# Last two images' experts: products halved in place by GpSimd, summed and turned by TensorE, 64-row expert products

**Trace summary.** How to read it: one execution, slowest core, us unless ns; L and a number is a source line. 1 busy time by engine, 2 the same in 40 slices (tenths; PEclk the granted TensorE clock), 3 DMA queues, 4 the chain that set the end, 5 groups by cost and what they waited for, 6 DMA issues and landing times.

```text
span 234.4 us, 2786 instructions
## 1 busy us (share of the span) xinstructions
PE 205.7 (88%) x987; PEld 102.5 (44%) x987; DVE 151.6 (65%) x364; ACT 109.6 (47%) x170; POOL 72.8 (31%) x88
## 2 busy tenths in 40 slices
PE   6899899989997889899799999999999996682494
PEld 1545343735342435445345443543533433261382
DVE  2789666578159546846886787486835467999070
ACT  3533545575954552685345337664546751110101
POOL 8140000070403000110213577003776300874940
PEclk9999999999999999999999999999999999998578
DMA  3770000000000000000000000100000200000022
GB/s 101 137 166 15 3 0 0 0 1 3 1 0 0 3 0 0 0 0 3 0 1 0 3 1 9 35 0 3 0 0 0 49 0 0 0 0 0 0 48 45
DMA packets 3341, 3.67 MB, mean 16 GB/s; under 512 B 2176, under 2 KB 2432, under 8 KB 3328
## 3 DMA queue, kind: packets, MB, share of 16 engines
q1 hardware_dynamic: 3328, 3.50, 6.9%
HBM read 2.45 MB, written 1.05 MB: 15 GB/s over the span
## 4 chain that ended last, share of the span: by engine, by line
PE 62%; DVE 22%; ACT 6%; POOL 3%; issue 3%; DMA 1%; SPq 1%; DVEq 0%; POOLq 0%
PE acc L498 24%; DVE rowmax L1064 7%; PE ring L559 6%; PE ring L491 5%; PE ring L560 5%; PE ring L473 4%; PE ring L601 3%; PE ring L602 2%; DVE prod L1205 2%; DVE qst L1056 2%; DVE stats L1097 1%; ACT prob L870 1%; PE ring L535 1%; PE ring L462 1%; PE ring L583 1%
## 5 line engine op out<-in xcount | busy, mean ns | idle before, releaser
L873 ACT ACTIVATE prob<-ring,shift 128x1024 f32<-128x1024 f32 x32 | 35.6, 1113 | 36.6 <-PE ring L560 36.5
L1064 DVE TENSOR_REDUCE rowmax<-ring 128x1 f32<-128x1024 f32 x32 | 37.7, 1218 | 11.4 <-PE ring L473 11.3
L373 POOL TENSOR_TENSOR sm<-sm,minus_half 128x8 f32<-128x8 f32 x8 | 15.8, 1974 | 83.6 <-DVE sm L1107 83.6
L870 ACT ACTIVATE prob<-ring 128x1024 f32<-128x1024 f32 x32 | 32.0, 1026 | 16.7 <-PE ring L491 16.6
L498 PE MATMUL acc<-prob,val 128*64 128x512 f32 x128 | 31.1, 605 | 1.0 <-ACT prob L870 1.0
L498 PE MATMUL acc<-prob,u 128*64 128x512 f32 x128 | 31.2, 606 | 0.3 <-ACT prob L873 0.3
L559 PE MATMUL ring<-zst 128*128 128x512 f16 x64 | 24.5, 384 | 3.8 <-DVE rowmax L1064 2.7
L1205 DVE TENSOR_TENSOR prod<-ring,gate 128x1024 f32<-128x1024 f32 x16 | 19.3, 1219 | 12.0 <-PE ring L602 12.0
L473 PE MATMUL ring<-qst,kst 96*128 96x512 f32 x64 | 22.4, 436 | 2.3 <-DVE kst L1061 1.0
L560 PE MATMUL ring<-zsw,zst 128*128 128x512 f16 x64 | 24.3, 379 | 0.0
L491 PE MATMUL ring<-kst,qst 98*128 98x512 f32 x64 | 20.8, 423 | 3.0 <-DVE kst L1077 1.2
(11 more groups left out here) (152 smaller groups left out, 316.1 us busy)
## 6 DMA issues: line engine op xcount, KB each, us to landing
xin<-in_x SPq DMA_DIRECT2D x8, 256.0 KB, 4.0
out<-ob SPq DMA_DIRECT2D x6, 128.0 KB, 2.3
e_in<-in_L_ffn_expert_w SPq DMA_DIRECT2D x2, 128.0 KB
out<-ob SPq DMA_DIRECT2D x4, 64.0 KB, 2.0
eb_in<-in_L_ffn_expert_b SPq DMA_DIRECT2D x8, 2.0 KB
wo<-in_L_conv_wo SPq DMA_DIRECT2D x2, 8.0 KB, 2.2
r_in<-in_L_ffn_router_w SPq DMA_DIRECT2D x2, 2.0 KB
w<-in_L_conv_wq SPq DMA_DIRECT2D x1, 16.0 KB, 3.2
```

The costliest lines, as they stand in the source:

```text
L373: pool.tensor_tensor(sm[:, 3, :], sm[:, 2, :], minus_half[:, :], ALU.pow).then_inc(s_rs, 1)
L870: act.activation(prob1[:, j % DEEP, :], flat(filled(act, f"st{j}", b)), ACT.Exp).then_inc(s_p1, 1)
L873: act.activation(prob2[:, j % DEEP, :], flat(filled(act, f"s{j}", b)), ACT.Exp, bias=shift[:, :], accum_out=rsum2[b % 2][:, j:j + 1]).then ...
L1064: dve.tensor_reduce(rowmax[:, tile:tile + 1], flat(filled(dve, f"mx{tile}", b)), AX.X, ALU.max).then_inc(s_mx, 1)
```

**Starting point.**

| | value |
|---|---|
| time, median of 3 | 237.38 us |
| the profiled execution: time, span | 236.11 us, 234.4 us |
| PE, PEld busy | 205.7 us (88%), 102.5 us (44%) |
| DVE busy | 151.6 us (65%) |
| ACT, POOL busy | 109.6 us (47%), 72.8 us (31%) |
| chain that ended last | PE 62%, DVE 22%, ACT 6%, POOL 3% |

**Reference program.**

```python
# x: (4, 64, 32, 32); per image 64 channels, 1024 positions
q, k, v = wq @ xf, wk @ xf, wv @ xf                     # 32 x 1024 each
att = softmax(k.T @ q, axis=-1)
x = x + wo @ (att @ v.T).T
t = tokens(x)                                            # (4, 1024, 64)
n = layernorm(t); t = t + softmax(n @ n.T) @ n
w = layernorm(t)
probs = softmax(w @ router_w + router_b)                 # 8 experts, top 2, renormalized
y = t + sum over the top 2 of p_k * (w @ expert_w[k] + expert_b[k])
out = y turned back to (4, 64, 32, 32)
```

**Change tried.** For all images w is transposed two tiles at a time (four transposes for eight, 64 rows each), rounded into w_hi and its remainder stored in w_lo. An expert call multiplies two tiles, one in rows 0 to 63 and one in rows 64 to 127, each with e1 and e2 in those rows, in four products for each tile: w_hi and w_lo with e1 and e2. The router uses a block weight r_blk. For images 2 and 3 GpSimd only adds the upper four experts' products onto the lower four, in place (VectorE does so for the last pair, twice, and nobody for image 2's first pair); TensorE starts sums with residual and bias in acc1 and acc2, and adds the rest on, turned. Image 2's tree, its residual step, its copy of the bias, its transpose and 16 of the filler products are gone, and the order on VectorE, TensorE and ScalarE changes in the tail.

```diff
-TAIL = [("e0", 2), ("e1", 2), ("wT", 3), ("e2", 2), ("rt", 3), ("e3", 2), ("e0", 3), ("e1", 3), ("yT", 2),
-        ("e2", 3), ("e3", 3)]
+TAIL = [("e0", 2), ("e1", 2), ("e2", 2), ("wT", 3), ("e3", 2), ("rt", 3), ("e0", 3), ("e1", 3), ("e2", 3), ("e3", 3)]
...
@@ gpsimd
-            experts(2)
-            ...
+            pool.wait_ge(s_w, B)
+            for b, pairs in ((2, (1, 2, 3)), (3, (0, 1, 2))):
+                for n, g in enumerate(pairs):
+                    pool.wait_ge(s_prod, (T // 2) * b + g + 1)
+                    pool.tensor_tensor(prod[:, g, 0:E // 2], prod[:, g, 0:E // 2], prod[:, g, E // 2:E],
+                                       ALU.add).then_inc(s_half, 1)
@@ tensor
             def w_transposed(b):
                 buf = take("wT", b)
-                for h in range(2):
-                    pe.wait_ge(s_w, 2 * b + h + 1)
-                    for tile in range(h, T, 2):
-                        c = col(tile)
-                        mm = pe.transpose(flat(buf)[:, c:c + P], wdup[:, tile].rearrange("p a c -> p (a c)"), ident[:, :])
-                    mm.then_inc(s_fill if h else s_wT, 1)
+                pe.wait_ge(s_w, b + 1)
+                w_flat = wn[:, :, :].rearrange("p t c -> p (t c)")
+                for g in range(T // 2):
+                    mm = pe.transpose(buf[:, 0, g * P:(g + 1) * P], w_flat[:, g * P:(g + 1) * P], ident[:, :])
+                mm.then_inc(s_fill, 1)
...
             def route(b):
-                for tile in range(T):
-                    toks = wst[b % 2][:, col(tile):col(tile) + P]
-                    mm = pe.matmul(buf[:, 0, tile * 2 * E:(tile + 1) * 2 * E], toks, r12[:, :, :].rearrange("p a e -> p (a e)"),
-                                   start=True, stop=True)
+                for g in range(T // 2):
+                    where = buf[:, 0, g * 4 * E:(g + 1) * 4 * E]
+                    both = r_blk[:, :, :, :].rearrange("p h a e -> p (h a e)")
+                    pe.matmul(where, w_hi[b % 2][:, g * P:(g + 1) * P], both, start=True, stop=False)
+                    mm = pe.matmul(where, w_lo[b % 2][:, g * P:(g + 1) * P], both, start=False, stop=True)
...
             def experts(b, g):
                 buf = take(f"e{g}", b)
-                for h in range(2):
-                    toks = wst[b % 2][:, col(2 * g + h):col(2 * g + h) + P]
-                    pe.matmul(buf[:, h, :], toks, e1[:, :], start=True, stop=False)
-                    mm = pe.matmul(buf[:, h, :], toks, e2[:, :], start=False, stop=True)
+                products = [(w, e) for w in (w_hi[b % 2], w_lo[b % 2]) for e in (e1, e2)]
+                for n, (w, e) in enumerate(products):
+                    for h in range(2):
+                        rows = slice(h * C, (h + 1) * C)
+                        mm = pe.matmul(buf[:, h, :], w[rows, g * P:(g + 1) * P], e[rows, :], start=(n == 0), stop=(n == 3))
                 mm.then_inc(s_fill, 1)
...
+            def start_sums(b, tiles, bank):
+                for t in tiles:
+                    pe.matmul(bank[:, t % len(tiles) * P:(t % len(tiles) + 1) * P],
+                              tok2[b % 2][:, 2 * t:2 * t + 2, :].rearrange("p h c -> p (h c)"), ident[:, :],
+                              start=(t == tiles[0]), stop=False)
+                for t in tiles:
+                    pe.matmul(bank[:, t % len(tiles) * P:(t % len(tiles) + 1) * P],
+                              eb_blk[:, 2 * t:2 * t + 2, :].rearrange("p h c -> p (h c)"), gate_t[:, :],
+                              start=False, stop=False)
+
+            def add_experts(b, t, n, where, last):
+                for e in range(n):
+                    mm = pe.matmul(where, prod[:, t, e].rearrange("p h c -> p (h c)"), ident[:, :],
+                                   start=False, stop=(last and e == n - 1))
+                mm.then_inc(s_sums, 1)
...
+            experts(2, 0)
             att2_transposed(3)
             gates_transposed(2)
-            experts(2, 0)
             experts(2, 1)
-            expert_bias(2)
-            pe.wait_ge(s_gbs, 3)
-            keep_clock(12, acc2)
+            experts(2, 2)
+            ...
+            start_sums(2, range(4), acc1)
+            pe.wait_ge(s_prod, (T // 2) * 2 + 1)
+            add_experts(2, 0, E, acc1[:, 0:P], False)
             w_transposed(3)
-            experts(2, 2)
+            experts(2, 3)
             route(3)
-            experts(2, 3)
-            keep_clock(4, acc2)
             experts(3, 0)
             experts(3, 1)
-            y_transposed(2)
+            for t in range(1, 4):
+                pe.wait_ge(s_half, (T // 2) * 2 + t)
+                add_experts(2, t, E // 2, acc1[:, t * P:(t + 1) * P], t == 3)
+            experts(3, 2)
             gates_transposed(3)
-            experts(3, 2)
-            experts(3, 3)
-            ...
+            pe.wait_ge(s_ob, 3)
+            ...
+            start_sums(3, range(2), acc1)
+            experts(3, 3)
+            for t in range(2):
+                pe.wait_ge(s_half, (T // 2) * 2 + 4 + t)
+                add_experts(3, t, E // 2, acc1[:, t * P:(t + 1) * P], t == 1)
+            start_sums(3, range(2, 4), acc2)
+            pe.wait_ge(s_half, (T // 2) * 2 + 6)
+            add_experts(3, 2, E // 2, acc2[:, 0:P], False)
+            pe.wait_ge(s_tail_v, 2)
+            add_experts(3, 3, E // 4, acc2[:, P:2 * P], True)
@@ scalar
             def round_w(b):
-                ...
-                    act.activation(wst[b % 2][:, h * CHUNK:(h + 1) * CHUNK], ring[:, buf, h, :], ACT.Copy).then_inc(s_wr, 1)
+                act.activation(w_hi[b % 2][:, :], filled(act, "wT", b)[:, 0, :], ACT.Copy).then_inc(s_wr, 1)
...
                 if j == 5:
                     round_w(2)
+                if j == 6:
+                    gap_exp(2)
             copy_att2(3)
-            gap_exp(2)
             copy_gates(2)
-            copy_bias(2)
             round_w(3)
             gap_exp(3)
-            result(2)
+            act.wait_ge(s_out[0], 32)
+            act.wait_ge(s_sums, 4)
+            act.activation(ob[0][:, :], acc1[:, :], ACT.Copy).then_inc(s_ob, 1)
             copy_gates(3)
@@ vector
             def normalize2(b):
-                for h in range(2):
-                    tiles = slice(h, T, 2)
-                    shape = [P, T // 2, 2, C]
-                    dve.tensor_tensor(wdup[:, tiles, :, :], cen2[:, tiles, :].unsqueeze(2).to_broadcast(shape),
-                                      sm2[:, 3, tiles].unsqueeze(2).unsqueeze(3).to_broadcast(shape), ALU.mult).then_inc(s_w, 1)
+                dve.tensor_tensor(wn[:, :, :], cen2[:, :, :], wide(sm2[:, 3, :], C), ALU.mult).then_inc(s_w, 1)
             def split_w(b):
-                ...
-                    lo = wst[b % 2][C:P, h * CHUNK:(h + 1) * CHUNK]
-                    dve.tensor_tensor(lo, ring[C:P, buf, h, :], lo.bitcast(F32), ALU.subtract).then_inc(s_ws, 1)
+                dve.tensor_tensor(w_lo[b % 2][:, :], ring[:, buf, 0, :], w_hi[b % 2][:, :].bitcast(F32),
+                                  ALU.subtract).then_inc(s_ws, 1)
...
+            dve.wait_ge(s_p2, T * B)
+            dve.reciprocal(rinv2[:, :], rsum2[1][:, :]).then_inc(s_t2, 1)
+            weigh_experts(2, 0)
             tokens2(3)
             stats_of_2(3)
-            weigh_experts(2, 0)
+            weigh_experts(2, 1)
             normalize2(3)
-            weigh_experts(2, 1)
+            weigh_experts(2, 2)
             split_w(3)
-            weigh_experts(2, 2)
+            weigh_experts(2, 3)
             top2(3)
-            weigh_experts(2, 3)
             for g in range(T // 2):
                 weigh_experts(3, g)
-            t = ON_VECTOR
-            dve.wait_ge(s_prod, (T // 2) * (B - 1) + t + 1)
-            dve.tensor_reduce(ysum[:, 2 * t:2 * t + 2, :], prod[:, t].rearrange("p e h c -> p h c e"), AX.X,
+            g = T // 2 - 1
+            dve.wait_ge(s_prod, (T // 2) * B)
+            dve.tensor_tensor(prod[:, g, 0:E // 2], prod[:, g, 0:E // 2], prod[:, g, E // 2:E], ALU.add).then_inc(s_tail_v, 1)
+            dve.wait_ge(s_tail_v, 1)
+            dve.tensor_tensor(prod[:, g, 0:E // 4], prod[:, g, 0:E // 4], prod[:, g, E // 4:E // 2],
                               ALU.add).then_inc(s_tail_v, 1)
```

More of the change, by code:

```diff
@@ L36 @@
 DEEP = 4
-ON_POOL = [0, 2]
-ON_VECTOR = 3
-SUM_ORDER = [1, 0, 3, 2]
 def per_tile(name, b):
@@ L120, in build @@
         r_in = sb("r_in", [P, E])
-        r12 = sb("r12", [P, 2, E], F32R)
+        r_blk = sb("r_blk", [P, 2, 2, E], F32R)
         rb_all = sb("rb_all", [P, E])
@@ L140, in build @@
         tok2 = two("tok2", [P, T, C])
-        wst = two("wst", [P, N], F32R)
+        w_hi = two("w_hi", [P, CHUNK], F32R)
+        w_lo = two("w_lo", [P, CHUNK], F32R)
         gate = two("gate", [P, 2 * T, E])
@@ L161, in build @@
         cen2 = sb("cen2", [P, T, C])
-        wdup = sb("wdup", [P, T, 2, C])
+        wn = sb("wn", [P, T, C])
         lg_1 = sb("lg_1", [P, T, E])
```

(81 more changed lines are left out.)

**Estimate beforehand.** The last images were taken as bound by one chain through GpSimd's sum of image 2, not a busy engine. 237.4 - 11.6 behind the gates - 0.5 ahead gives 225.3, plus a little for new waits: 225.8 us, range 222.3 to 231.0.

**Outcome.** Run time went down by 4.2%.

The changed kernel took 227.16 us (median of 4, 226.46 to 229.36) against 237.29 us: ratio 0.9578, 95% interval 0.9544 to 0.9611, or 10.0 us less. The forecast was 225.8 us, range 222.3 to 231.0. Times are medians of all executions; ratios leave out a few executions that were over 1.5% slower than the fastest of the same kernel.

A forecast was written before the change was run, and what follows sets the result against it.

The forecast's parts named there:

- The last images are bound by a chain through GpSimd, not by a busy engine: Tail: GpSimd adds image 2 up until 220.0 us, TensorE's transpose waits behind it, though nothing of image 3 needs it.
- 9.6 us from the gates to the end, where 21.2 passed: Behind image 3's gates: multiplications 4.7, halvings about 1.1, products 0.4, copy and store 3.4; -11.6 us.
- two products, 0.4: Behind VectorE's two halvings in the tail: TensorE's remaining share of the chain, 0.4 us.
- Image 3's w: -2.5 us ahead of the gates, by one piece instead of two: Normalization falls from 2.92 us in two pieces to about 0.75 in one; one round and split replace two; -2.5 in all.
- The early multiplication adds 1.2 us: Image 2's multiplication, placed ahead of the last tokens, adds 1.2 us ahead of image 3's gates.
- gap exponential: Ahead of the last softmax tile: adds about 0.7 us but returns most of it as earlier gates.
- Without its filler (products whose result nobody reads) TensorE may meet a half clock, +1: Ahead of image 3's gates: TensorE idles without filler, so transposes and routing may run at half clock, +1 us.
- Row halves overlap, the middle pays little: Expert calls, eight products for four: row halves overlap; if not, eight middle calls cost 0.9 more each, +7.4, about 233.
- the way to a slower kernel: Row halves run one after another in all sixteen expert calls, fully exposed: +15, about 240 us; chance of slower 0.04.
- products of 64 columns overlap already at 0.24 us each: Ground for row overlap: eight products of 512 columns take 1.94 us, 0.24 each, while 128 columns alone take 0.15.
- Net about -0.5 ahead of the gates: Sum ahead of image 3's gates: shorter w work, early multiplication, gap exponential and possible half clock, about -0.5 us.
- an allowance of 0.5 for new waits: Whole kernel: a little added for new waits, from the sum of 225.3 to the forecast of 225.8 us.

**Why the prediction was right, and which term was mis-sized.**

The main cause of the 10.0 us is the tail behind image 3's gates. Before, TensorE's list had image 2's transposes, which waited for GpSimd's sum of image 2 (done at 220.0 us), ahead of image 3's last two expert calls. VectorE waited 6.3 us in one piece for these. With the new tail alone (order and sums behind the last softmax tile), on the old way to make w (the normalized tokens that the experts multiply), the kernel took 228.4 us, ratio 0.9622: 9.0 of the 10.0 us. Not one wait alone did it: moving those transposes behind the experts on TensorE gained nothing (ratio 0.9972, interval 0.9926 to 1.0017), since ScalarE copied image 3's gates behind image 2's result; freeing both lists, with GpSimd's trees (its sums of eight experts in three steps) kept, gained 4.2 us (233.28 us). The other 4.8 us of the tail came with the rest of the new tail taken together (no trees on GpSimd, multiplications earlier, GpSimd held off VectorE, no filler); they were not parted further. The clock is a part of what the old tail lost. Behind its wait TensorE ran image 2's four transposes in 1.09 us and the eight expert products at 0.43 us each, where 0.63 and 0.23 are seen at full clock: by an estimate from these figures 2.1 us of the old tail. No run took the low clock away alone.

Point by point:

- *The last images are bound by a chain through GpSimd, not by a busy engine.* Right: TensorE's wait of 7.7 us for image 2's sum is gone, and of VectorE's 6.3 us for the expert product 1.3 are left.
- *9.6 us from the gates to the end, where 21.2 passed.* Mis-sized, and this is the term that failed. It took 12.9 us (212.36 to 225.3) where 21.0 had passed (213.44 to 234.4; 21.2 counts from the start of the last gate instruction), a saving of 8.1 instead of 11.6. The forecast followed VectorE's chain, four multiplications and two halvings, and put TensorE's share behind it at "two products, 0.4". But TensorE had become the engine that sets the end. Its list behind the gates holds the gates' transpose, eight products that start the sums, an expert call of 1.03 and fourteen additions. VectorE was done with its halvings at 219.63, 7.3 us behind the gates instead of 5.8, mostly because it waited 1.3 us for the last expert call. From there TensorE needed 2.2 us instead of 0.4, until 221.80: the last four products that start sums and the last six additions (0.45, 0.64 and 1.55 us) alone take 2.6 us. And TensorE comes late to this list: twelve additions for image 2, 2.88 us, and an expert call stand in front, so that gates ready at 212.36 were turned at 214.16. With nine of those twelve additions left out the kernel took 225.09 us, 2.1 us less by the medians, and 11.2 us from the gates to the end.
- *Image 3's w: -2.5 us ahead of the gates, by one piece instead of two.* Right in size, but only in part for that reason. From the normalization's start to the logits (the router's sums) 6.6 us (202.07 to 208.67) became 4.05 (204.14 to 208.19). With the new w in the old tail, where a GpSimd addition runs beside the normalization, it still took 5.1 us (202.20 to 207.34); with the old w in the new tail, where GpSimd is held back, 5.0 (205.29 to 210.26). So either gives about 1.5 us alone, and the forecast did not name GpSimd. The step behind it, logits to gates, fell by another 0.6 us (4.8 to 4.2), not foreseen.
- *The early multiplication adds 1.2 us.* Hardly: from the start of the last softmax tile to the tokens 4.6 us pass (193.90 to 198.53), and 4.8 passed before (191.66 to 196.45). 0.61 us of the multiplication do stand in the chain ahead of the tokens; image 2's gates, ready 2.6 us behind the start of that tile instead of 4.6, make up for it. The gap exponential (ScalarE's for image 2's gates, moved ahead of the last tile) does hold that tile back by 0.7 us, as forecast: it starts 1.11 us behind the start of its last score product instead of 0.41.
- *Without its filler (products whose result nobody reads) TensorE may meet a half clock, +1.* It didn't: the granted clock was 1.00 from 196 to 222 us. The sums take the filler's place, 8.0 of 8 us busy from 196 to 204.
- *Row halves overlap, the middle pays little.* The overlap is right: with both tiles of a call in the same 64 rows, so that nothing can overlap, a call took 1.96 us instead of 1.04 and the kernel 244.32 us. That was the way to a slower kernel, forecast at 240. The middle did not pay but gained: from the attention's transposes near 95 us to the last softmax tile but one 93.3 us pass instead of 94.2, with the new w in either tail. A part of it is that four transposes of w take 0.44 us in TensorE's list where eight took 0.87; the rest was not followed. The argument given for the overlap, that products of 64 columns overlap already at 0.24 us each, was a weak one: in this trace a 512-column product of full size takes 0.23 us too.
- *Net about -0.5 ahead of the gates.* The terms that the forecast names add up to about -0.3, with the gap exponential's 0.7 wholly given back.

The forecast of 225.8 us came within 1.4 us of 227.16, and that is partly luck: 3.5 us too much were credited behind the gates, and by the medians 1.5 us too little ahead of them (2.0 instead of 0.5); an allowance of 0.5 for new waits covered some of the rest. The two profiles show only 1.1 us ahead of the gates, because the changed kernel's profiled execution lost 2.4 us to its clock in code that the change leaves alone: its first products, near 8 us, took 0.63 us instead of 0.40 and left it 0.8 us late, and the stretch of low clock near 92 us (0.50 from 92 to 94 us) cost 1.6 us. Without these it would be 3.5 us. Neither is the change's. The kernel before with only image 2's transposes moved has the low clock near 92 us as well (0.60 from 92 to 95 us), and the changed kernel with nine additions left out has not; and the changed kernel with both tiles in the same rows begins with products of 0.39 us.

**What to carry to other kernels.**

Follow a released chain through every engine's list: what waits behind an item on one list often waits behind it on another too, and moving one alone can gain nothing. When work moves from a slow engine to a fast one, price all of that engine's items behind the point, and those it must finish first, not just the last ones: here that was 3.3 us. Products with 64 rows that come in two row halves cost about half of what they do in one (a call of 1.04 us against 1.96); the way to see it is to put both in the same half. And see what GpSimd does beside a VectorE instruction on the chain: holding it back gave 1.6 us here with the old w (6.6 to 5.0 us).

**What the runs showed of the hardware.**

Products in rows 0 to 63 and in rows 64 to 127 run at the same time, and in lists as short as here their order made no difference to the time: with four of one half listed ahead of four of the other, they still began in pairs (two within 0.03 us of each other) and the kernel took 227.26 us against 227.16. Who moves them, the engine or the translation of the program, is not shown. The Trainium skill, page "TensorEngine Tiling (Array Packing)", section "Key Properties", says that different tiles of the array can do weight loads and products in parallel. The runs agree: eight such products in 1.04 us, and in 1.96 us once they share their rows.

VectorE's multiplication of two SBUF operands took 1.78 us when it began 0.02 us behind a GpSimd addition of 1.26 us (its operands in SBUF too), and 0.69 us with GpSimd idle. The Trainium skill, page "SBUF — State Buffer", section "SBUF: two separate sides", says that a GpSimd operation that reads SBUF and a VectorE operation with two SBUF inputs contend for an exclusive port pair, held for the whole instruction by the one that starts first. The numbers agree with that but for 0.15 us: the multiplication ended 0.54 us after the addition did (203.98 against 203.44), where alone it takes 0.69. VectorE's multiplication by the gates, with one operand in PSUM, kept its 1.22 us beside GpSimd's halvings (from 214.72 us, GpSimd at work from 214.99).

An fp32 product of 128 columns that is no transpose leaves two records 0.12 us apart, so twelve additions show as x24 in 2.88 us; four transposes show as x4 in 0.60. An addition costs TensorE 0.24 us, twice the 0.12 of one record.
